# A fused image-tower kernel: gate slots cleared at another place, the first expert step of the schedule moved, and the router's rank work split over two engines

## What was changed

The four clears of the gate slots on DVE come after attention step 0. The eleven slots of d's step -1 come after all attention slots that any division of step 3 needs. Of the router, two 128x512 operations of every group (the product with the `lower` table and the sum of the two comparisons) are issued on POOL, in slot 8, ahead of that slot's division; the exponential is one slot earlier on ACT, and on DVE the comparisons stand together in slot 6, the rank, the selection and the gates together in slot 10, so that the gates of a group are worked one step sooner.

```diff
+        def router_earlier(t):          # POOL
+            pool.wait_ge(S["eq_ready"], t + 1)
+            nc.gpsimd.tensor_tensor(tiles(EQM[:]), tiles(EQ[:]), c("lower", 64).unsqueeze(1).broadcast_to([128, 8, 64]),
+                                    ALU.mult).then_inc(S["eqm_ready"], 1)
+            pool.wait_ge(S["gt_ready"], t + 1)
+            pool.wait_ge(S["eqm_ready"], t + 1)
+            wait(pool, "rank_ready", t)
+            nc.gpsimd.tensor_tensor(BEFORE[:], GT[:], EQM[:], ALU.add).then_inc(S["before_ready"], 1)
 
         def step(t, u):                 # POOL
             for n in range(12):
+                if n == 8 and has(t - 2):
+                    router_earlier(t - 2)
                 ...
                     # ACT
-                if n == 5 and has(t - 2):
+                if n == 4 and has(t - 2):
                     router_exp(t - 2)
                 ...
         def router_equal(t):            # DVE
             wait(dve, "eqm_ready", t)
             nc.vector.tensor_tensor(pairs(EQ[:]), rivals(), own(), ALU.is_equal).then_inc(S["eq_ready"], 1)
-            dve.wait_ge(S["eq_ready"], t + 1)
-            wait(dve, "before_ready", t)
-            nc.vector.tensor_tensor(tiles(EQM[:]), tiles(EQ[:]), c("lower", 64).unsqueeze(1).broadcast_to([128, 8, 64]),
-                                    ALU.mult).then_inc(S["eqm_ready"], 1)
         def router_rank(t):
-            dve.wait_ge(S["gt_ready"], t + 1)
-            dve.wait_ge(S["eqm_ready"], t + 1)
-            wait(dve, "rank_ready", t)
-            nc.vector.tensor_tensor(BEFORE[:], GT[:], EQM[:], ALU.add).then_inc(S["before_ready"], 1)
             dve.wait_ge(S["before_ready"], t + 1)
             ...
                     # DVE, slots
                 if has(t - 2):
                     if n == 3:
                         router_shift(t - 2)
+                    if n == 5:
+                        router_probs(t - 2)
                     if n == 6:
-                        router_probs(t - 2)
-                    if n == 7:
                         router_greater(t - 2)
+                        router_equal(t - 2)
                     if n == 10:
-                        router_equal(t - 2)
-                    if n == 11:
                         router_rank(t - 2)
-                if has(t - 3):
-                    if n == 1:
-                        router_select(t - 3)
-                    if n == 2:
-                        router_gates(t - 3, u + 1)
+                        router_select(t - 2)
+                        router_gates(t - 2, u)
                 ...
                     # stage d: POOL, ACT, PE, DVE alike (on DVE the clears stand ahead of this yield)
+        yield
         for t in range(-1, STEPS + 1):
             yield from step(t, t % 4)
                 ...
                     # second_schedule
-    parts += ["c"] * c_slots + ["c", "c"] * 8 + ["c"] * (2 * c_slots - 4 - 6) + ["d"] * d_units + ["c"] * 9
+    parts += ["c"] * c_slots + ["d"] + ["c"] * (3 * c_slots - 6 + 9) + ["d"] * d_units
```

## The computation

```python
# h: (128 images, 256 tokens, 64 channels), float32
h = tokenizer(x)                       # (128, 64, 64, 64) -> (128, 256, 64)
h = h + linear_attention(layernorm(h))
# the third block works on v = layernorm(h)
a = rmsnorm(v, ln1_w)
q, k, w = a @ wq.T, a @ wk.T, a @ wv.T         # 4 query heads, 2 key heads, rotary
att = softmax(where(causal, q @ k.T / 4, -1e30))
x = v + (att @ w) @ wo.T
flat = rmsnorm(x, ln2_w).reshape(-1, 64)
probs = softmax(flat @ router_w.T)             # 8 experts
tp, ti = top_k(probs, 2)
weights = scatter of tp / (sum(tp) + 1e-9) at ti
for e in range(8):
    hh = silu(flat @ w1[e].T) * (flat @ w3[e].T)     # hidden width 170
    out += weights[:, e] * (hh @ w2[e].T)
h = h + x + out
```

## Where the time went without the edit

| | |
|---|---|
| time, median of 3 runs | 594.39 us (593.57 to 596.93) |
| profiled execution, its own time | 593.79 us |
| span of that execution, slowest core | 592.0 us (all cores 583.6 to 592.0) |
| busy share PE, DVE, ACT, POOL | 84%, 66%, 52%, 42% |
| mean granted TensorE clock, cores 0 to 7 | 0.913 to 0.932 of full speed |
| chain that ended last: DMA into `d_gate_slots` | 3% of the span |

### One profiled run, no edit

One profiled execution on the slowest core, in us unless ns is written; L12 is line 12 of the kernel. 1 busy time (PEld: TensorE's weight loads), 2 busy tenths in 40 slices (PEclk: granted clock), 3 DMA queues, 4 the chain that ended last, 5 costly groups with the idle time before them and its releaser, 6 DMA issues. The chain is left out here.

```text
span 592.0 us, 11219 instructions; the slowest of 8 cores (583.6 to 592.0 us)
## 1 busy us (share of the span) xinstructions
PE 494.9 (84%) x4064; PEld 284.6 (48%) x4076; DVE 389.7 (66%) x763; ACT 310.6 (52%) x688; POOL 245.8 (42%) x230
## 2 busy tenths in 40 slices
PE   1797988988889765657899999999296989999997
PEld 0343554455444334553665767667163434444443
DVE  2654888988999786766438486598256775454543
ACT  3676777867754323421436657566357354343442
POOL 0046667567222022241124546443245355655551
PEclk9999999999999797757559999999758999999999
DMA  8960033120000002000200001000930237675510
GB/s 239 343 213 2 1 144 143 21 125 1 3 1 3 0 2 87 1 1 0 75 0 2 2 1 37 2 2 3 198 73 3 45 74 157 135 157 114 120 40 19
DMA packets 17175, 38.29 MB, mean 65 GB/s; under 512 B 6624, under 2 KB 6880, under 8 KB 16096
## 3 DMA queue, kind: packets, MB, share of 16 engines
q1 hardware_dynamic: 17120, 37.57, 23.9%
HBM read 34.29 MB, written 1.18 MB: 60 GB/s over the span
## 5 line engine op out<-in xcount | busy, mean ns | idle before, releaser
L2040 PE MATMUL bank<-h,d_wsb 64*128 64x512 f32 x176 | 88.6, 629 | 8.8 <-DVE d_hidden L2097 6.6
L1998 ACT ACTIVATE d_silu<-bank 128x512 f32<-128x512 f32 x88 | 52.5, 597 | 74.6 <-PE bank L2041 71.6
L1253 POOL TENSOR_TENSOR c_pr<-c_pr,c_rsum 128x512 f32<-128x512 f32 x48 | 50.5, 1055 | 77.4 <-DVE c_rsum L1636 77.4
L1338 ACT ACTIVATE c_pr<-bank,c_mx 128x128 f32<-128x128 f32 (+1 forms) x128 | 52.5, 421 | 53.5 <-DVE c_mx L1629 53.5
L2041 PE MATMUL bank<-d_gate_slots,d_wsb 64*128 64x512 f32 x128 | 66.3, 638 | 0.0
L1629 DVE TENSOR_REDUCE c_mx<-bank 128x2 f32<-128x512 f32 (+1 forms) x48 | 32.8, 685 | 48.4 <-PE bank L1434 36.7
L2097 DVE TENSOR_TENSOR d_more_hidden<-d_silu,bank 128x512 f32<-128x512 f32 x56 | 38.3, 684 | 31.9 <-ACT d_silu L1998 31.6
L630 DVE TENSOR_TENSOR a_prod<-bank,a_q 128x512 f32<-128x512 f32 x64 | 43.7, 684 | 15.5 <-PE bank L534 15.0
L388 ACT ACTIVATE a_wbc<-bank 128x512 f32<-128x512 f32 x64 | 34.6, 593 | 35.6 <-PE bank L556 35.6
L1978 POOL TENSOR_TENSOR d_gate_slots<-h,d_gate_slots 128x512 f32<-128x512 f32 x32 | 41.6, 1313 | 22.9 <-DMA d_gate_slots<-gate_lines 22.9
L2040 PEld LDWEIGHTS bank<-h,d_wsb 64*128 64x128 f32 x176 | 29.8, 190 | 41.7 <-DVE d_hidden L2097 16.5
(11 more groups left out here) (245 smaller groups left out, 1154.2 us busy)
## 6 DMA issues: line engine op xcount, KB each, us to landing
a_x<-in_x SPq DMA_DIRECT2D x4, 2048.0 KB, 12.1
d_gate_slots<-gate_lines SPq DMA_DIRECT2D x16, 512.0 KB, 8.5
a_early<-in_x SPq DMA_DIRECT2D x3, 2048.0 KB, 28.4
d_gate_slots<-gate_lines SPq DMA_DIRECT2D x16, 252.0 KB
a_early<-in_x SPq DMA_DIRECT2D x4, 512.0 KB, 9.9
h<-c_ft SPq DMA_DIRECT2D x16, 128.0 KB, 2.4
d_gate_slots<-gate_lines SPq DMA_DIRECT2D x8, 168.0 KB
d_wsb<-in_wd SPq DMA_DIRECT2D x1, 1056.0 KB, 4.7
```

The source lines that it names most:

```text
L1253: nc.gpsimd.tensor_tensor(p, p, each(RSUM[n % 4][:, 0:segments], 512 // segments), ALU.mult).then_inc(S["probs_ready"], 1)
L1338: last = nc.scalar.activation(PR[n % 4][:, o], pS[n % 3][:, o], ACT.Exp, bias=MX[n % 3][:, b:b + 1], accum_out=SUM[n % 4][:, b:b + 1])
L1998: nc.scalar.activation(SG[k][:], pH1[own(t, n)][:], ACT.Silu).then_inc(S["silu_ready"], 1)
L2040: nc.tensor.matmul(pH1[own(t, n)][:], wsb[gate_rows, cols], F2[u][gate_rows, :], start=True, stop=True)
```

## Forecast, written ahead of the run

The prediction took the kernel, where the change acts, to be bound by one blocked queue (POOL waiting for late gates), not by any engine. Sum: 594.4 - 16.5 + 2 = 580 us, range 574 to 588.

## On the chip

Faster: a run takes 0.76% less time than it did.

| | before | after |
|---|---|---|
| time, median of 20 runs | 594.36 us (592.56 to 597.11) | 592.01 us (585.97 to 596.13) |
| after : before, with its 95% interval | | 0.9924 (0.990 to 0.9948) |
| profiled execution, its own time; span of its slowest core | 593.79; 592.0 us | 593.64; 591.8 us |
| median span of the 8 cores in that execution | 589.6 us | 584.3 us |

A forecast was written before the change was run, and what follows sets the result against it.

The forecast's parts named there:

- PE's wait for the gates goes, and with it most of the half clock behind it: Before the first expert units: PE's 10.4 us wait for a late division goes, plus about 6 us of half clock; 16.5 us.
- The clears and the loads happen one or two attention steps sooner: On DVE and the gate loads: both come earlier, removing one cause of POOL's 15.0 us wait before its first token multiplication.
- The clears cost DVE the same as before, only earlier: On DVE in the attention steps: moving the gate clears forward adds no cost; no time was counted for it.
- The router's give-back: POOL gets two operations of about 1.27 us per group ahead of a division; 0.5 us a group, 2 us lost.
- The first expert units keep their order on PE, so the gain should reach the end: At the handover to the experts: PE order is unchanged and later experts are PE-bound, so the gain lasts; no separate size.
- The way to the slower side: Router: POOL and DVE wait mutually, four groups each stall PE some 4 us, clock falls again; about 600 us; slower: 0.03.

## Review

### Why the prediction was wrong

The forecast was 580 us, from 574 to 588; 592.0 us were measured, 0.9924 of the time before. The direction was right, the size was not.

- *PE's wait for the gates goes, and with it most of the half clock behind it: 16.5 us.* The mechanism was right, the term too large: from attention step 3 to the first expert matmul the median core takes 36.6 us instead of 49.2, which is 12.6. The half clock did not vanish: the spells that begin between 400 and 460 us last 17.1 to 20.5 us together in every core, where they had lasted 27.3 us or more. They are not the whole of the shortfall, though: in the kernel with the new schedule alone and no clears on DVE they last 10.2 us in seven of eight cores, and it still takes 36.2 us there. How the 4 missing us divide stays open. That kernel takes 0.9784 of the time before, some 13 us less.
- *The clears and the loads happen one or two attention steps sooner.* That is true of the clears alone. On core 1 they begin at 324.1 us instead of 401.7, but the loads are issued from 398.2 us instead of 405.1, since they also wait for the gates. With the new schedule alone and no clears on DVE the gate loads are issued from 405.5 us, no sooner than before, and yet POOL's first multiplication begins at 427.1 us without a wait, where it had begun at 416.4 after one of 14.5 us. So it is the new place of the multiplication, behind the divisions, that takes the wait away.
- *The clears cost DVE the same as before, only earlier.* This step failed. The four clears used to delay an attention step that had a long wait ahead of it anyway; now they stand between steps 0 and 1 and leave a gap of 1.46 us on PE in every core. Steps 0 to 2 take 106.7 us in the median core instead of 105.0. In two of the eight profiled cores the clock fell to half for 17 us right behind the gap, worth 8 us in the one that was recorded in full. Over 18 executions 14 of 144 core spans are of this long kind; the other 12 of these 14 are known by span and mean clock alone. With eight cores and the slowest as the metric, 10 of the 18 executions had such a core and took 591.8 to 594.7 us; the others took 586.0 to 588.3. With the clears replaced by small loads none of 32 core spans was long, and the time fell from 592.0 to 587.1 us; with the schedule alone and no clears on DVE none of 24 was. At the rate of 14 in 144 these 56 spans would hold five. With the new schedule, the early clears on DVE and the old router 3 of 24 were long.
- *The router's give-back: POOL's two operations ahead of a division, 2 us.* The place was wrong. In the attention steps they cost next to nothing: with the router alone moved, steps 0 to 2 take 105.0 us as before and step 3 to the first expert matmul 49.8 against 49.2.
- *The first expert units keep their order on PE, so the gain should reach the end.* This step failed too. The order on PE is kept, but each of the first units waits for ACT and DVE in turn, and there the router's new slots stand ahead of the units' work: two table loads of 1.28 us ahead of unit 1's silu, and both comparisons ahead of unit 2's product. The stretch from the first expert matmul to the product of half group 2 takes 52.2 us instead of 47.6. It takes 52.2 with the router alone moved and 47.6 to 48.0 with the schedule alone, so this loss is the router's. How it divides between the exponential's slot and the comparisons was read from the trace and not tried by itself. Behind this stretch the experts take 100.8 us as against 100.7, as the prediction had it.
- *The way to the slower side: POOL and DVE wait for each other in the router, and each group stalls PE, 22 us in all.* The router does lose time, 5 us and not 22, but not in this way. The router alone took 600.1 us, 1.0092 of before, and 4.6 us of that lie in the first expert units. On core 0 of the changed kernel DVE waited 0.7 us in all for POOL's two operations.

The main cause of the measured outcome: taking the wait away gains some 12 us (the schedule alone, clears not on DVE: 582.2 us against 594.4). The router's new places give back about 5, in the first expert units (with them added: 587.1 us), and the clears at their new place another 5 of the slowest core (with them added: 592.0 us), nearly all as a spell of half clock in one core or a few. The ratios to the kernel before run the same way: 0.9784, 0.9857, 0.9924. So the miss of 12 us has three terms: the wait gained 12.2 us and not 16.5, the router cost 4.9 and not 2, and the clears cost 4.9 and not nothing.

Two pages bear on the first expert units. The Trainium skill, "SBUF — State Buffer", section "SBUF: two separate sides", says that DVE and GpSimd share one pair of ports as an exclusive lock, and that a DVE operation with two SBUF inputs contends for it with a GpSimd operation that reads SBUF. The trace agrees: the comparison for equality takes 1.74 to 1.76 us in all four groups of the changed kernel. In three of them it meets POOL's residual sum (itself 1.71 to 1.73 us beside it and 1.27 in the kernel before), in the fourth two of POOL's multiplications by gates. It had taken as little as 0.67 us before, and with the router alone moved it took 0.68 us in the one group in which POOL was idle beside it. The Trainium skill, "ScalarE: Activation LUTs", section "What ACT_TABLE_LOAD costs", gives about 1283 ns for a table load and about 1380 ns more for a drain. The trace agrees with the first, at 1.28 us, and not with the second: the load starts 0.02 us after the exponential has ended (435.08 + 0.26, then 435.36), and the silu 0.01 us after the load (435.36 + 1.28, then 436.65). So here a switch costs 1.3 us, and the measurement decides.

### What to carry to other kernels

Where every engine keeps its program order, work that is moved off a wait is placed anew in front of somebody: read, on each engine that it touches, which instruction now stands behind it, and above all in a stretch where units pass one by one through several engines. With the slowest of eight cores as the metric, such a small gap at a busy place cost this kernel by the chance that one core of eight loses its clock there and not by its own length; so look at the spans of all cores and not at one trace.

### What the runs showed of the hardware

The same program with the same gap gives full clock on one core and 17 us of half clock on another. In the changed kernel cores 0 and 5 both had PE busy 8.54 of 10 us between 320 and 330 us, with a gap of 1.46 us in it; core 0 stayed at 1.00, core 5 was at 0.50 from 330 to 340. Of the 16 profiled cores with this gap, eight in the changed kernel and eight in the one with the new schedule, the early clears and the old router, three had the spell. So a single profiled core cannot price a change at such a place.
